# A four-layer graph network: W1 loaded and used in column halves, the last group of the last layer taken graph by graph, new orders on every engine

### What is the reference?

```python
# layer 0: hypergraph convolution, twice, with relu and layer norm between
H = (adj != 0); w = adj[0]; P = Dinv * H @ Binv * H.T
h = layer_norm(relu(P @ (x @ W1.T) + b1), gamma, beta)
x = ln(x + (P @ (h @ W2.T) + b2 + x))
# layer 1: graph attention
Wh = x @ W; e = leaky_relu(Wh @ a1 + (Wh @ a2).T, 0.2)
att = softmax(where(adj > 0.5, e, -9e15), axis=1)
x = ln(x + elu(att @ Wh))
# layer 2: graph convolution
A = max(H, I); x = ln(x + tanh(dinv * A * dinv @ (x @ Wg) + b))
# layer 3: node weights from attention
q, k = split(x @ Wqk); v = x @ Wv
w = mask * sum(q * (adj @ (k * mask)), -1) / sqrt(256)
x = ln(x + softmax(w)[:, None] * v)
```

### What was edited?

W1 comes in two transfers, one for each half of its columns, and h is split into the steps h_a (chunks 0 and 1) and h_b (chunks 2 and 3), with a semaphore each; in TensorE's order px:1 stands between h_a:0 and h_b:0. The last layer's steps take a unit in place of a group: units 0 to 2 are the first three groups, and units 3 and 4 are the two graphs of the last group, whose u and v go to separate banks (graph 1 uses the banks of group 0). In the last group VectorE normalises graph 1, and ScalarE graph 0. There are 25 warms where there were 29. Some small loads share a semaphore, and the orders of all four engines are new (those of ScalarE and GpSimd aren't shown).

```diff
 PE_ORDER = """
     warm:0 warm:1 warm:2 warm:3 warm:4 warm:5 warm:6 warm:7 warm:8 warm:9 warm:10 warm:11 warm:12 warm:13 warm:14
-    warm:15 warm:16 warm:17 warm:18 warm:19 warm:20 D_cols:0 warm:21 warm:22 warm:23 D_cols:1 D_rows:0 S_product:0
-    warm:24 warm:25 S_product:1 warm:26 D_rows:1 warm:27 px:0 warm:28 px:1 h:0 W2_mean h:1 S_product:2 W2_beta
-    S_product:3 y:0 ss:0 D_rows:2 qk_product D_rows:3 px:2 py:0 px:3 h:2 ss:1 wa_product y:1 h:3 ss:2 y:2 py:1 x1T:0
-    y:3 py:2 x1T:1 wh:0 ss:3 wh1_rows:0 wh:1 py:3 x1T:2 wh1_rows:1 hp:0 wh:2 x1T:3 wh1_rows:2 hp:1 wh:3 nx:0 hp:2
-    wh1_rows:3 agg:0 nx:1 hp:3 agg:1 nx:2 x3T:0 z:0 agg:2 nx:3 u:0 agg:3 wrows:0 x3T:1 z:1 v:0 u:1 x3T:2 z:2 wrows:1
-    x3T:3 u:2 v:1 wrows:2 z:3 u:3 v:2 wrows:3 v:3
+    warm:15 D_cols:0 D_cols:1 S_product:0 D_rows:0 D_rows:1 warm:16 warm:17 warm:18 warm:19 warm:20 px:0 S_product:1
+    warm:21 warm:22 h_a:0 px:1 h_b:0 warm:23 warm:24 W2_mean h_b:1 S_product:2 h_a:1 S_product:3 y:0 D_rows:2 W2_beta
+    ss:0 px:2 qk_product h_a:2 D_rows:3 h_b:2 py:0 px:3 ss:1 wa_product y:1 h_b:3 h_a:3 py:1 x1T:0 ss:2 y:2 wh:0 x1T:1
+    wh1_rows:0 py:2 y:3 hp:0 wh:1 x1T:2 ss:3 wh1_rows:1 wh:2 wh1_rows:2 py:3 nx:0 hp:1 agg:0 x1T:3 hp:2 wh:3 nx:1
+    wh1_rows:3 agg:1 hp:3 nx:2 x3T:0 z:0 agg:2 u:0 nx:3 z:1 x3T:1 agg:3 wrows:0 u:1 x3T:2 v:0 z:2 wrows:1 u:2 x3T:3
+    v:1 wrows:2 z:3 u:3 v:2 v:3 u:4 wrows:3 v:4 wrows:4
 """
 DVE_ORDER = """
-    const w_cols HT_of:0 B_inv:0 HT_of:1 HTB_early:0 B_inv:1 D_early:0 HTB_early:1 D_early:1 PT_of:0 PT_of:1 W1_low
-    gamma_sums px_low:1 HT_of:2 HT_of:3 beta_sums B_inv:2 B_inv:3 W2_center r_high_a:1 D_inv loops r_high_b:1
-    b2_halved degrees h_var:0 PT_of:2 r_low_a:1 y_of:0 PT_of:3 px_low:2 v0:0 mask_of:0 px_low:3 wa_cols r_high_a:2
-    r_high_b:2 norm0:0 mask_of:1 r_low_a:2 h_var:1 y_of:1 r_high_a:3 r_low_a:3 smask_cols h_var:2 r_high_b:3 v0:1
-    y_of:2 norm0:1 v0:2 norm0:2 h_var:3 e_mask:0 y_of:3 e_rec:0 v0:3 e_mask:1 v1_pos:0 norm0:3 e_rec:1 v1:0 e_mask:2
-    v1_pos:1 norm1:0 e_rec:2 v1:1 v1_pos:2 norm1:1 e_mask:3 agg_b:0 e_rec:3 v1:2 v2:0 v2_stat:0 v1_pos:3 norm1:2
-    norm2:0 v1:3 agg_b:1 x3_low:0 norm1:3 agg_b:2 v2:1 v2_stat:1 v2:2 uz:0 norm2:1 agg_b:3 v2_stat:2 w_max:0 x3_low:1
-    v2:3 v2_stat:3 norm2:2 p_of:0 uz:1 norm2:3 x3_low:2 w_max:1 v3:0 uz:2 p_of:1 x3_low:3 v3:1 norm3:0 w_max:2 uz:3
-    norm3:1 p_of:2 w_max:3 v3:2 p_of:3 v3:3 norm3:2 norm3:3
+    const HT_of:0 w_cols B_inv:0 HT_of:1 HTB_early:0 B_inv:1 D_early:0 D_early:1 PT_of:0 HTB_early:1 mask_of:0 PT_of:1
+    W1_low gamma_sums px_low:1 HT_of:2 B_inv:2 HT_of:3 B_inv:3 loops W2_center degrees smask_cols b2_halved D_inv
+    beta_sums PT_of:2 r_high_a:1 px_low:2 h_var:0 r_low_a:1 r_high_b:1 y_of:0 PT_of:3 v0:0 r_high_b:2 wa_cols
+    r_high_a:2 px_low:3 h_var:1 r_low_a:2 norm0:0 y_of:1 v0:1 r_high_b:3 r_high_a:3 r_low_a:3 h_var:2 mask_of:1
+    norm0:1 y_of:2 e_mask:0 e_rec:0 v0:2 v1_pos:0 norm0:2 v1:0 h_var:3 e_mask:1 e_rec:1 norm1:0 y_of:3 v0:3 e_mask:2
+    v1_pos:1 norm0:3 e_rec:2 v1:1 agg_b:0 v1_pos:2 norm1:1 v1:2 v2:0 e_mask:3 v2_stat:0 e_rec:3 agg_b:1 norm1:2
+    norm2:0 v2:1 v1_pos:3 v1:3 x3_low:0 v2_stat:1 norm1:3 agg_b:2 norm2:1 v2:2 v2_stat:2 uz:0 x3_low:1 agg_b:3 w_max:0
+    norm2:2 v2:3 v2_stat:3 uz:1 x3_low:2 p_of:0 norm2:3 w_max:1 v3:0 uz:2 x3_low:3 p_of:1 w_max:2 v3:1 p_of:2 uz:3
+    v3:2 w_max:3 uz:4 p_of:3 w_max:4 v3:3 p_of:4 v3:4 norm3:0 norm3:1 norm3:2 norm3:4
 """
...
-    ROW_SUMS = (0, 1, 2, 3)
-
-    ON_DVE = (((0,),) * 4,) * 4
+    UNITS = tuple((g, tuple(range(G))) for g in range(NG - 1)) + tuple((NG - 1, (q,)) for q in range(G))
+
+    ON_DVE = (((0,),) * 4, ((0,),) * 4, ((0,),) * 4, ((0,), (0,), (0,), (1,)))
...
+        def u_of(g, q):
+            if g == NG - 1:
+                return ps[:, (2 * g + 1, 1)[q], 0:D]
+            return rows_of(g, 1)[:, q, :]
+
+        def v_of(g, q):
+            if g == NG - 1:
+                return ps[:, (2 * g, 0)[q], 0:D]
+            return rows_of(g, 0)[:, q, :]
...
-            sp.dma_start(raw_w1[:], rows(w1_t)).then_inc(l_w1, 16)
+            sp.dma_start(raw_w1[:, :, 0:DH // 2], rows(w1_t)[:, :, 0:DH // 2]).then_inc(l_w1[0], 16)
+            sp.dma_start(raw_w1[:, :, DH // 2:DH], rows(w1_t)[:, :, DH // 2:DH]).then_inc(l_w1[1], 16)
             sp.dma_start(flat_x[:, G:2 * G, :], x[:, G:2 * G, :]).then_inc(l_x[1], 16)
...
-            def h(g):
+            def h_half(g, half, chunks):
                 if g not in H_SPLIT:
                     pe.wait_ge(s_fthi[0], done(g))
-                    pe.wait_ge(l_w1, 16)
+                    pe.wait_ge(l_w1[half], 16)
                 else:
                     pe.wait_ge(s_ftlo[0], nth(H_SPLIT, g))
                     pe.wait_ge(s_w1lo, 1)
-                if g == NG - 1:
-
-                    pe.wait_ge(s_wa, 1)
-                for m in range(KH):
+                for m in range(KH)[chunks]:
                     dst = ps[:, 2 * g + 1 - m // 2, m % 2 * G * N:(m % 2 + 1) * G * N]
                     if g not in H_SPLIT:
                         last = plain_product(dst, lambda k: raw_w1[:, k, feature_chunk(m)],
@@ -450,9 +462,16 @@
                     else:
                         last = split_product(dst, lambda s, k: W1[s][:, k, feature_chunk(m)],
                                              lambda w, k: FT[w][:, g, k, :, :].rearrange("p q n -> p (q n)"))
-                    if m % 2:
-
-                        last.then_inc(s_h, 1)
+                return last
+
+            def h_a(g):
+                if g == NG - 1:
+
+                    pe.wait_ge(s_wa, 1)
+                h_half(g, 0, front).then_inc(s_h, 1)
+
+            def h_b(g):
+                h_half(g, 1, back).then_inc(s_hb, 1)
...
-            def u(g):
+            def u(i):
+                g, graphs = UNITS[i]
                 pe.wait_ge(s_ftlo[3], done(g))
                 pe.wait_ge(s_uvlo, 1)
-                for q in range(G):
-                    last = split_product(rows_of(g, 1)[:, q, :], lambda s, k: FT[s][:, g, k, q, :],
-                                         lambda w, k: WUV[w][:, k, 0:D])
-                last.then_inc(s_u, 1)
-
-            def v(g):
+                if i == len(UNITS) - 1:
+
+                    pe.wait_ge(s_erow, G)
+                for q in graphs:
+                    split_product(u_of(g, q), lambda s, k: FT[s][:, g, k, q, :],
+                                  lambda w, k: WUV[w][:, k, 0:D]).then_inc(s_u, 1)
+
+            def v(i):
+                g, graphs = UNITS[i]
                 pe.wait_ge(s_ftlo[3], done(g))
                 pe.wait_ge(s_uvlo, 1)
 
                 pe.wait_ge(s_z, done(g))
-                for q in range(G):
-                    last = split_product(rows_of(g, 0)[:, q, :], lambda s, k: FT[s][:, g, k, q, :],
-                                         lambda w, k: WUV[w][:, k, D:2 * D])
-                last.then_inc(s_v, 1)
-
-            def wrows(g):
-                pe.wait_ge(s_wcol, done(g, G))
-                for q in range(G):
-                    nc.tensor.transpose(rows_of(g, 1)[:, q, 0:N], wcol[:, g, q:q + 1].to_broadcast([N, N]), ident[:]
+                if i == len(UNITS) - 1:
+
+                    pe.wait_ge(s_v3, G)
+                for q in graphs:
+                    split_product(v_of(g, q), lambda s, k: FT[s][:, g, k, q, :],
+                                  lambda w, k: WUV[w][:, k, D:2 * D]).then_inc(s_v, 1)
+
+            def wrows(i):
+                g, graphs = UNITS[i]
+                pe.wait_ge(s_wcol, each(g, graphs[-1]))
+                for q in graphs:
+                    nc.tensor.transpose(u_of(g, q)[:, 0:N], wcol[:, g, q:q + 1].to_broadcast([N, N]), ident[:]
...
+            def norm3(i):
+                g, graphs = UNITS[i]
+                for q in graphs:
+                    if q in on_dve(3, g):
+                        dve.wait_ge(s_rstd[3], i + 1)
+                        T.tensor_scalar(X[:, g, q, :], V[:, g, q, :], mv[:, 3, g, q, 0:1], rstd[:, 3, g, q:q + 1],
+                                        ALU.subtract, ALU.mult).then_inc(s_xn[3], 1)
...
-            def w_max(g):
-                dve.wait_ge(s_wrow, done(g, G))
-                T.reduce_max(nwmax[:, g, :], rows_of(g, 1)[:, :, 0:N], AX.X, negate=True).then_inc(s_wmax, 1)
-
-            def p_of(g):
-                if g in ROW_SUMS:
-                    dve.wait_ge(s_erow, nth(ROW_SUMS, g) * G)
-                    T.reciprocal(prec[:, g, :], psum[:, g, :]).then_inc(s_prec, 1)
+            def w_max(i):
+                g, graphs = UNITS[i]
+                dve.wait_ge(s_wrow, each(g, graphs[-1]))
+                if len(graphs) == G:
+                    T.reduce_max(nwmax[:, g, :], rows_of(g, 1)[:, :, 0:N], AX.X, negate=True).then_inc(s_wmax, 1)
                 else:
-                    dve.wait_ge(s_psum, g + 1 - len([p for p in ROW_SUMS if p < g]))
-                    T.reciprocal(prec[:, g, :], ps[:, 2 * g + 1, N:N + G]).then_inc(s_prec, 1)
```

(126 more changed lines are left out.)

96 lines of the change are left out of this document (42 added, 54 removed).

### Where does the old version spend its time?

The page is one execution under the profiler, slowest core; times in us unless marked ns, Lnnn a source line. Parts: engine busy times, 40 slices in busy tenths (PEclk is TensorE's granted clock), DMA queues, the critical chain, the costliest instruction groups (busy, mean ns, idle before and its releaser), DMA issues.

```text
span 103.6 us, 1980 instructions; the slowest of 8 cores (101.4 to 103.6 us)
## 1 busy us (share of the span) xinstructions
PE 94.1 (91%) x622; PEld 86.6 (84%) x622; DVE 79.4 (77%) x280; ACT 59.9 (58%) x158; POOL 50.4 (49%) x96
## 2 busy tenths in 40 slices
PE   5999999999999999999999999979999999999000
PEld 5999999998889999999987978857999897999000
DVE  1505499958358969688757989799999999999940
ACT  1300645961464360655498999799774775649230
POOL 2000000566599979987978923409225262422440
PEclk9999999888888999999999999999999999999995
DMA  2979989920000000000000000000000000002222
GB/s 72 192 149 128 293 228 277 309 88 0 0 0 6 0 0 0 0 3 6 0 0 3 0 0 0 0 3 0 6 0 0 0 0 0 9 0 101 104 101 101
DMA packets 5019, 5.65 MB, mean 55 GB/s; under 512 B 1168, under 2 KB 3728, under 8 KB 5008
## 3 DMA queue, kind: packets, MB, share of 16 engines
q1 hardware_dynamic: 4576, 5.52, 19.8%
q10 hardware_dynamic: 432, 0.01, 0.2%
HBM read 4.47 MB, written 1.05 MB: 53 GB/s over the span
## 4 chain that ended last, share of the span: by engine, by line
PE 68%; DVE 21%; ACT 3%; issue 3%; POOL 1%; POOLq 0%; DVEq 0%; ACTq 0%
PE ps L345 13%; PE ps L350 9%; PE ps L476 9%; PE ps L339 9%; DVE bn L730 4%; PE ps L473 4%; PE ps L431 4%; PE ps L490 4%; DVE VY L850 3%; PE ps L523 3%; DVE VY L826 2%; PE ps L496 2%; DVE VY L807 2%; PE ps L530 2%; PE ps L380 2%
## 5 line engine op out<-in xcount | busy, mean ns | idle before, releaser
L1080 POOL TENSOR_TENSOR vare<-mv,eps 128x2 f32<-128x2 f32 x16 | 3.8, 235 | 24.4 <-DVE mv L733 24.2
L1001 ACT ACTIVATE X<-VY,nmr,rstd 128x256 f32<-128x256 f32 x16 | 9.6, 598 | 7.1 <-POOL nmr L1087 7.1
L730 DVE BATCH_NORM_STATS2 bn<-VY 128x6 f32<-128x256 f32 x32 | 11.9, 415 | 0.0
L1084 POOL TENSOR_TENSOR rstd<-vare,neg_half 128x2 f32<-128x2 f32 x16 | 11.2, 701 | 0.0
L350 PE MATMUL ps<-ones 128*128 128x128 f32 x58 | 9.8, 331 | 1.1 <-DVE ones L583 1.1
L350 PEld LDWEIGHTS ps<-ones 128*128 128x128 f32 x58 | 9.2, 244 | 1.1 <-DVE ones L583 1.1
L928 ACT ACTIVATE r<-ps,b_sb 128x256 f32<-128x256 f32 x16 | 6.7, 472 | 5.5 <-PE ps L339 3.5
L1047 POOL TENSOR_TENSOR HTB<-HTx,Binv 128x256 f32<-128x256 f32 x2 | 1.2, 612 | 17.7 <-DVE Binv L655 17.7
L339 PE MATMUL ps<-wuv_hi,FT_hi 128*128 128x256 f32 x32 | 9.6, 300 | 0.0
L339 PE MATMUL ps<-wuv_lo,FT_hi 128*128 128x256 f32 x32 | 8.9, 279 | 0.0
L339 PE MATMUL ps<-wuv_hi,FT_lo 128*128 128x256 f32 x32 | 8.9, 279 | 0.0
(11 more groups left out here) (151 smaller groups left out, 297.2 us busy)
## 6 DMA issues: line engine op xcount, KB each, us to landing
raw_w<-in_w_t SPq DMA_DIRECT2D x2, 512.0 KB, 9.3
out_x<-X SPq DMA_DIRECT2D x3, 256.0 KB, 2.5
adjT<-in_adj_t SPq DMA_DIRECT2D x2, 256.0 KB, 7.5
X<-in_x SPq DMA_DIRECT2D x2, 256.0 KB, 6.8
X<-in_x SPq DMA_DIRECT2D x1, 512.0 KB, 12.8
raw_qk_t<-in_wqk_t SPq DMA_DIRECT2D x1, 512.0 KB, 8.7
raw_gat_t<-in_gat_w_t SPq DMA_DIRECT2D x1, 256.0 KB, 6.4
raw_gat<-in_gat_w SPq DMA_DIRECT2D x1, 256.0 KB, 7.9
```

What stands on the lines that cost most here:

```text
L730: T.bn_stats(bn6[:, layer, g, q, :], V[:, g, q, :]).then_inc(s_bn[layer], 1)
L1001: A(X[:, g, q, :], V[:, g, q, :], ACT.Identity, scale=rstd[:, layer, g, q:q + 1], bias=nmr[:, layer, g, q:q + 1]).then_inc(s_xna[layer], 1)
L1084: P.tensor_tensor(rstd[:, layer, g, :], vare[:, layer, g, :], neg_half[:, 0:G], ALU.pow).then_inc(s_rstd[layer], 1)
```

### How fast was the old version?

| | |
|---|---|
| time, median of 2 runs | 105.9 us (105.69 to 106.11) |
| time of the profiled execution | 105.44 us |
| its span on the slowest core (3) | 103.6 us |
| spans of the eight cores | 101.4 to 103.6 us |
| mean granted TensorE clock, by core | 0.959 to 0.987 |
| busy: TensorE, VectorE, ScalarE, GpSimd | 94.1, 79.4, 59.9, 50.4 us |
| share of the chain of waits | TensorE 68%, VectorE 21%, ScalarE 3% |
| issue of a DMA to landing: W1 or W2 (512 KB), a store of 256 KB, of 128 KB | 9.3, 2.5, 2.3 us |

### Did it help?

The edit cost 2.2% of the run time.

| | before | after |
|---|---|---|
| time, median | 106.04 us (104.36 to 106.65, 10 executions) | 107.46 us (107.05 to 108.90, 11 executions) |
| ratio, after to before | | 1.0218, 95% interval 1.0157 to 1.0279 |
| median of the eight cores' spans, profiled execution | 102.1 us | 105.2 us |
| first degree product starts, mean of the cores | 7.91 us | 6.97 us |
| first z product of the last layer starts, mean | 72.55 us | 72.79 us |

The change made the kernel 2.2% slower; the interval, 1.6 to 2.8%, is clear of no change. The ratio leaves out executions in which a die or a core was late, so it is not the ratio of the two medians, 1.013. The last four rows are read from the timelines of all eight cores of each profiled execution.

What follows compares the result with a forecast made beforehand. The prediction took TensorE to set the pace at first and VectorE to be the bottleneck from 77 us. It summed 105.9 - 0.9 (head) - 0.9 (tail) + 0.5 (stores) = 104.6 us and put 104.5, range 103.2 to 105.9.

Steps and rivals of the forecast that it cites:

- The store term: Tail: all five stores leave within about 1.5 us at 0.4 us of issue each; 0.5 us taken back.
- strongest way to a slower time: Reordered middle opens waits and bunched 1 MB stores queue, 1.5 us beyond the gains: 106.5 us; over 2% slower 0.08.
- The gain of the last stage: Last layer's tail: 0.3 us ahead of the last statistics plus 0.6 us behind them, 0.9 us gained.
- 0.6 us behind the last statistics: Last unit is graph 1, normalised by VectorE instead of ScalarE, without the nmean step: about 0.6 us less.
- 0.8 us of normalisations moved away: VectorE, last layer: two normalisations, 0.41 us each, move behind the last statistics; 0.8 us less in front.
- 0.5 us for the steps that the single graphs add: VectorE, last group: one more w_max (about 0.3), one reciprocal and one product (0.3), 0.5 us more.
- The gain of the head: TensorE's head: four fewer warm-up products at 0.22 us each, 0.9 us gained if nothing behind them stalls.

### Why was the prediction wrong?

The forecast was 104.5 us, from 105.9, by 0.9 us won in the head, 0.9 us won in the last stage, and 0.5 us given back at the stores. The change is 2.2% slower. On the mean core of one execution each the span grew by 2.85 us (102.28 to 105.13): 0.24 us up to the first z product of the last layer, 0.09 us less from there to the last normalisation, and 2.70 us in the stretch behind it, where only stores are under way.

**The store term was mis-sized, and it is the main cause.** The new VectorE order normalises the graphs of the first groups behind the last group's statistics (mean and variance for its layer norm), so that the five stores of a core, 1 MB, leave within 2.3 us instead of 8. The prediction had them leave within about 1.5 us and took back 0.5 us, for the issues. The stretch from the last normalisation to the end of the span grew from 2.72 to 5.56 us (medians of the cores), 2.8 us, while the work before it ended at the same time (99.36 and 99.52 us on the mean core). With nothing but two normalisations of the first groups made late, the old kernel is 1.0247 times as long (1.0163 to 1.0331), and that stretch is 4.95 us. With them put back, the changed kernel fell from 1.0309 (1.0234 to 1.0385) to 1.0190 (1.0129 to 1.0252) times the kernel before on one chip, and its usual core from 104.2 to 103.05 us. With 0.39 MB of the late stores left out, at the same issues, waits and number of packets, the changed kernel was 1.0115 times the kernel before (1.0064 to 1.0165, on another chip), and the stretch 3.9 us. That last run says that the queue is one of bytes: the prediction priced the 0.4 us of issue of each store, and had no term in its sum for a later landing. Landing takes 2.5 us (median) when the stores are apart, and 4.0, up to 5.0, when they are together, on all eight cores at once. Whether the core's own DMA engines or the memory that the cores share is the limit was not tried. Queueing stores did stand in the prediction, beside waits in the middle, as its strongest way to a slower time, 106.5 us, but it gave a slowdown of over 2% a chance of only 0.08.

**The gain of the last stage, 0.9 us, measured 0.1.** From the first z product to the last normalisation it is 26.82 us before and 26.73 after. Of the two parts of the forecast one came: 0.6 us behind the last statistics, where VectorE normalises the last graph, measured 0.58 (2.06 us from the last statistics to the last normalisation, and 1.48 after). The other failed: the last statistics were to come 0.3 us earlier, 0.8 us of normalisations moved away less 0.5 us for the steps that the single graphs add, and they come 0.49 us later (24.76 and 25.25 us from the first z product). Both terms were mis-sized. The prediction took VectorE for the bottleneck from 12.85 busy us of 13.00, in a row that has TensorE at 13.00 of 13.00; what bears it out is that VectorE waits for only 0.47 of the 24.76 us. How its work and its waits changed shows on core 2 of four kernels: before, before with the two normalisations late, changed with them put back, and changed (stretch, its us, then busy us of TensorE, its weight loads, VectorE, ScalarE and GpSimd, clock, DMA share, GB/s):

```profile
73.80:98.56 24.76, 21.96 (x158) 20.22 (x156) 24.30 (x91) 15.78 (x46) 9.06 (x28) 1.00 0.06 23
...
70.95:95.57 24.62, 21.88 (x158) 20.18 (x156) 23.82 (x89) 15.77 (x46) 8.99 (x28) 1.00 0.01 2
...
70.83:96.71 25.88, 21.92 (x158) 20.20 (x156) 24.77 (x92) 14.95 (x44) 9.52 (x32) 0.99 0.08 22
...
71.05:96.32 25.27, 21.97 (x158) 20.23 (x156) 24.12 (x90) 15.15 (x44) 9.45 (x32) 1.00 0.01 1
```

Moving the two normalisations away took 0.46 us of work off VectorE in the old kernel, but 0.34 us of new waits took its place, so that 0.12 us came. In the changed kernel it was worth 0.62 us (25.87 and 25.25 us on the mean core), still less than the 0.8 counted. And with the normalisations where they were, the rest of the change made the stretch 1.11 us longer (24.76 and 25.87): 0.47 us more work, as priced, and 0.64 us of waits that had no term. Which reordered step opens them was not tried.

**The gain of the head, 0.9 us, came and was lost.** The first degree product (the first matrix product behind the warm-up) starts 0.94 us earlier, with five warm-up products fewer ahead of it. By the first z product of the last layer nothing is left of it. One warm-up product more behind it costs 0.22 us, and TensorE has waits that it had not. Core 2 of after and core 0 of before, both at the full granted clock through that stretch, show them (us in total, times, longest):

```profile
PE ps L542 <- ACT VY L1004: 0.6, 1, 0.6
PE ps L361 <- ACT FTP L938: 0.5, 1, 0.5
PE ps L535 <- ACT wh L986: 0.3, 1, 0.3
PE ps L594 <- DVE wcol L856: 0.3, 1, 0.3
```

and before:

```profile
PE ps L530 <- ACT X L1001: 0.5, 1, 0.5
PE ps L523 <- ACT VY L970: 0.3, 1, 0.3
```

That is 1.7 for 0.8 us, 0.6 of the difference ahead of the last stage. The sum had no term for such waits. Which of the reordered steps opens which wait was not tried. The warm-up products on their own had been judged wrongly as well: four fewer in the old kernel started the first z product 0.89 us earlier and took 0.6 us off the median core, and nothing off the time (0.9992, 0.9949 to 1.0034). Six of eight cores then waited for weights; that this holds up the slowest core, which sets the time, is likely but not shown.

**A third cost, for the slowest core of some executions.** On a chip with the changed kernel beside that of before, the median of the slowest core's span was 1.7 us above that of the usual core, where it was 0.8 before. It says little of the ratio: in the three of five executions on which the 1.0309 rests the difference is 0.8, 0.9 and 1.9 us, in the other two 3.0 and 3.6, and the kernel before has one of 2.5 among its nine. The late cores that the profiles caught are of two kinds. In one VectorE waits 0.7 to 2.3 us for the node mask ahead of W2's centring, and the first product with W2 comes later by that. In the other, the 5 us late core among them, VectorE's sums of beta wait for GpSimd's low part of W2: the old order did these sums some 13 us before that step, and the new one starts the last of them 0.1 us before it, behind small steps that need the node mask and b2. The three latest cores, 3 to 5 us late, have TensorE busy at a granted clock of 0.50 for 3.4 us behind such a wait, which costs them some 1.7 us more, an estimate from half the speed over 3.4 us. W1 in two transfers adds one issue ahead of those loads; whether that delays them was not tried by itself. With the sums put ahead of what GpSimd waits for, and the steps that need the two loads behind them, no core was over 1.1 us above the median in six executions. What this is worth stays open, as that kernel opened a wait of 1.4 us elsewhere.

Of what the normalisations put back don't explain, 1.9%, the trace shows 0.8 us at the stores, three of which still leave together (3.5 for 2.7 us behind the last normalisation), and 0.5 us in the last stage (27.30 for 26.82 us); the rest isn't settled.

The granted clock doesn't tell the profiled executions of before and after apart. In both, two cores have a stretch of 15 us at 0.81, from 17 to 19 us on, four have one of 6 us, and two have none.

### What carries over to other kernels?

Stores are work of the tail: look at when each result is final, and let its store leave then. Here 1 MB issued within 2.3 us at the end cost 2.8 us, where the issues had been priced at 0.5. Before counting work that is moved away from a full engine as a gain, ask what would have stood in its place: the same move gave 0.12 us in one order and 0.62 in another. A busy share near 1 over a stage doesn't say that each of its steps is on the chain. Fillers ahead of a load may be insurance for the slowest core. A step that waits for a load, put into an in-order queue ahead of something urgent, or 0.1 us from a step that can block it, shows in the slowest core of some executions, and one trace can miss it.

### What did the runs show of the hardware?

**A VectorE sum waits for a whole GpSimd instruction.** A VectorE sum of two SBUF tensors (128 x 256) takes 0.42 us alone. On core 0 of the changed kernel, where it ran once more beside its variants, it took 2.47 us, beside a GpSimd instruction of 2.37 us that had started 0.18 us before it:

```profile
24.96 2.47 DVE L622 TENSOR_TENSOR b_w<-b_w 128x256 f32<-128x256 f32 x1
...
24.78 2.37 POOL L1074 TENSOR_TENSOR w_lo<-raw_w2c,w_hi 128x1032 fp32r<-128x1032 f32 x1 [0.49 <-ACT w_hi L911]
```

The Trainium skill, SBUF — State Buffer, section "SBUF: two separate sides", says that a VectorE instruction with two SBUF inputs and a GpSimd instruction that reads SBUF share a port pair, that the one that starts first has it for the whole instruction, and that the other "fully blocks". The trace agrees: the sum ends at 27.43 us, 0.28 us behind the end of the other (24.78 + 2.37 = 27.15 us), and GpSimd's 2.37 us are no longer than with no such sum beside it (2.37 us with the sums of beta moved ahead). Where GpSimd starts 0.1 us into the sum, the sum keeps its 0.42 us.

**Landing depends on what else is landing.** Over all eight cores, a store of 128 to 256 KB landed 2.1 to 3.3 us after its issue (median 2.5) when the five were spread over 8 us, and 2.6 to 5.0 us after it (median 4.0) when they were issued within 2.3 us. The Trainium skill, DMA: Bandwidth & Descriptors, section "Latency and other measured facts", has the access latency of the memory rise under load and calls it the larger part of a transfer's fixed cost. The runs agree in direction; fewer bytes at the same issues brought the median back to 2.5 us, and they don't separate latency from rate.

**TensorE's granted clock fell behind a long wait.** In the 5 us late core TensorE waited 3.5 us in the middle of the head, up to 27.5 us, and had a granted clock of 0.50, the lower of its two levels (1.2 and 2.4 GHz), from 27.9 to 31.3 us. Waits of 3.4 us and of 1.9 us on two other late cores were followed by the same 3.4 us at 0.50; a wait of 1.9 us on a fourth core was not.
